# Two-layer graph attention on one core: second value product in f16 parts, biases by matmul, new instruction orders

**Profile.** The page is one execution under the profiler, slowest core; times in us unless marked ns, Lnnn a source line. Parts: engine busy times, 40 slices in busy tenths (PEclk is TensorE's granted clock), DMA queues, the critical chain, the costliest instruction groups (busy, mean ns, idle before and its releaser), DMA issues.

```text
span 1898.9 us, 54590 instructions
## 1 busy us (share of the span) xinstructions
PE 1839.2 (97%) x21129; PEld 1374.6 (72%) x21129; DVE 1704.8 (90%) x4013; ACT 1787.4 (94%) x4372; POOL 1306.0 (69%) x1576
## 2 busy tenths in 40 slices
PE   2699999999999999999999999999999999999997
PEld 1377777777777777777777777777777777777776
DVE  7899999999999999999999999999999999999984
ACT  4899999999999999999999999999999999999993
POOL 4576776776776776776776776776776776776762
PEclk9899999999999999999999999999999999999999
DMA  3556657666666656666656666666656666656653
GB/s 123 109 109 132 132 118 131 133 118 135 130 122 130 131 122 129 135 119 131 132 120 134 129 123 131 129 123 131 132 120 130 133 120 132 130 121 128 131 110 72
DMA packets 753889, 237.31 MB, mean 125 GB/s; under 512 B 717536, under 2 KB 752864, under 8 KB 753632
## 3 DMA queue, kind: packets, MB, share of 16 engines
q1 hardware_dynamic: 753632, 233.83, 60.9%
HBM read 31.61 MB, written 25.17 MB: 30 GB/s over the span
## 4 chain that ended last, share of the span: by engine, by line
PE 93%; DVE 3%; DMA 1%; ACT 1%; issue 1%; POOL 0%; SPq 0%; POOLq 0%; DVEq 0%
PE ps L688 14%; PE ps L691 13%; PE ps L689 13%; PE ps L725 9%; PE ps L741 6%; PE ps L793 4%; PE ps L754 4%; PE ps L707 3%; PE ps L710 3%; PE ps L704 3%; PE ps L786 3%; PE ps L783 3%; PE ps L780 3%; PE ps L738 2%; PE ps L756 2%; PE ps L683 2%
## 5 line engine op out<-in xcount | busy, mean ns | idle before, releaser
L326 POOL TENSOR_TENSOR eh<-fexp,hq 128x384 f32<-128x384 f32 x128 | 208.8, 1632 | 228.2 <-DVE fexp L579 228.2
L371 ACT ACTIVATE lk<-lk,mx 128x128 f32<-128x128 f32 x1024 | 312.1, 394 | 0.0
L688 PE MATMUL ps<-whi,h0T 128*128 128x384 f16 x768 | 254.2, 332 | 10.7 <-DMA h0T<-h0n 10.7
L689 PE MATMUL ps<-wlo,h0T 128*128 128x384 f16 x768 | 253.1, 330 | 0.0
L333 POOL TENSOR_TENSOR h0n<-h,h0n 128x384 f16<-128x384 f32 x128 | 117.3, 917 | 182.2 <-ACT h0n L417 182.2
L412 ACT ACTIVATE p<-ps,mx 128x128 f32<-128x128 f32 x768 | 212.8, 391 | 1.8 <-DVE mx L566 1.8
L527 DVE SCALAR_TENSOR_TENSOR qkT<-ps,inv,qkb 128x768 f32<-128x768 f32 x128 | 130.2, 1017 | 86.0 <-PE ps L710 86.0
L725 PE MATMUL ps<-vp,p1T 128*128 128x65 f32 x1536 | 196.0, 277 | 0.9 <-ACT p1T L439 0.9
L725 PEld LDWEIGHTS ps<-vp,p1T 128*128 128x128 f32 x1536 | 181.3, 192 | 1.3 <-ACT p1T L439 1.1
L427 ACT ACTIVATE lk<-lk,mx 128x128 f32<-128x128 f32 x512 | 169.3, 450 | 5.7 <-DVE mx L613 5.7
L691 PE MATMUL ps<-whi,h0T 128*128 128x384 f16 x768 | 169.1, 330 | 0.0
(11 more groups left out here) (162 smaller groups left out, 6698.6 us busy)
## 6 DMA issues: line engine op xcount, KB each, us to landing
xin<-in_x SPq DMA_DIRECT2D x128, 192.0 KB, 2.8
out_x<-res SPq DMA_DIRECT2D x128, 192.0 KB, 2.3
rows_d<-sdT SPq DMA_DIRECT2D x384, 2.0 KB
adj<-in_adj SPq DMA_DIRECT2D x16, 128.0 KB, 2.6
h0T<-h0n SPq DMA_TRANSPOSE x128, 2.7
p0Tb<-p0m SPq DMA_TRANSPOSE x128, 2.8
p0Ta<-p0n SPq DMA_TRANSPOSE x128, 4.1
h1T<-h1n SPq DMA_TRANSPOSE x128, 2.8
```

The costliest lines, as they stand in the source:

```text
L326: nc.gpsimd.tensor_tensor(eh[:, g % 2, :], fexp[:, g % 2, :], hq[:, g % 4, :], ALU.subtract).then_inc(s["eh"], 1)
L371: last = nc.scalar.activation(lk[:, g % 3, h, :], lk[:, g % 3, h, :], ACT.Exp, bias=mx0[:, g % 2, h:h + 1])
L688: mm(dst, xT[:, 0, c, :], whi[:, w, c, :], start=(c == 0), stop=False)
L689: mm(dst, xT[:, 0, c, :], wlo[:, w, c, :], start=False, stop=False)
```

**Timings so far.**

| | before |
|---|---|
| time, median of 3 runs (lowest to highest) | 1902.46 us (1902.26 to 1902.99) |
| time of the profiled execution | 1901.18 us |
| its span | 1898.9 us |
| TensorE matmuls, busy | 1839.2 us (97%) |
| VectorE, busy | 1704.8 us (90%) |
| ScalarE, busy | 1787.4 us (94%) |
| GpSimd, busy | 1306.0 us (69%) |
| chain that ended last | TensorE 93%, VectorE 3%, DMA 1%, ScalarE 1%, issue 1% |
| granted TensorE clock, mean | 0.993 |

**Task.**

```python
h = relu(layernorm(x))                       # [128, 128, 384]
# layer 1: 12 heads of 32
hh = einsum('bnd,ade->bane', h, W);  th = tanh(hh)
attn = leaky_relu(th @ w_src + swap(th @ w_dst), 0.2)
attn = softmax(where(adj, attn, -999.0))
feat = elu(merge_heads(attn @ hh + b))
gate = sigmoid(h @ H_w.T + H_b)
x = x + gate * feat + (1 - gate) * h
# layer 2: 6 heads of 64
h = relu(layernorm(x))
q, k, v = heads(h @ Wq + bq), heads(h @ Wk + bk), heads(h @ Wv + bv)
probs = softmax(q @ k.T / 8 + where(adj, 0, -9e15))
x = x + merge_heads(probs @ v) @ Wf + bf
```

**Patch.**

- The second attention's values (`vp`) and turned probabilities (`p1T`) are held as a high and a low f16 part. ScalarE writes the high parts, VectorE the low parts, out of PSUM. The value product becomes three f16 matmuls for each head.
- The biases of the gate and of the output projection are split into three bf16 parts during the setup and added by one more matmul each (`sel_b` times `hb3` or `fb3`) ahead of the projection. VectorE's `gb` operation and GpSimd's `x1b` operation go; the gate's tanh reads PSUM.
- The high part of the context (`cxn`) is written by GpSimd instead of ScalarE.
- `sdn` has 96 columns in place of 120, written by two VectorE operations in place of four; the target rows are laid flat by one DMA.
- The order of all engines, the PSUM banks, and the distance in steps between stages are chosen anew.

```diff
-        B_G, B_HH, B_SD, B_ZZ, B_PV0, B_QK = 1, 0, 4, 5, 5, 6
-        B_V, B_S, B_P1T, B_PV1, B_O = 4, 2, 2, 4, 5
+        B_G, B_HH, B_SD, B_ZZ, B_PV0, B_QK = 3, 4, 0, 5, 1, 2
+        B_V, B_S, B_P1T, B_PV1, B_O = 4, 5, 0, 0, 2
...
-        vp = sb("vp", [P, 3, HEADS, DH + 1])
+        vp = sb("vp", [P, 3, 2, HEADS, DH + 1], F16)
-        p1T = sb("p1T", [P, 2, HP, KC, N])
+        p1T = sb("p1T", [P, 2, 2, HP, KC, N], F16)
...
 # SyncE
-                    for n in range(3):
-                        sp.dma_start(rows_d[32 * n + 24:32 * n + 26, g % 2],
-                                     sdT[96 + 2 * AB * n:96 + 2 * AB * (n + 1), g % 2, :]).then_inc(dst_flat[g % 2], 16)
+                    sp.dma_start(rows_d[9:96:16, g % 2], sdT[0:96:4, g % 2, :]).then_inc(dst_flat[g % 2], 16)
...
 # GpSimd
-                    nc.gpsimd.tensor_tensor(x1b[:, g % 4, :], x1[:, g % 4, :], bfr[:], ALU.add).then_inc(s["x1b"], 1)
+                    nc.gpsimd.tensor_copy(cxn[:, g % 2, 0], cx[:, g % 2, :]).then_inc(s["cx_hi"], 1)
...
 # ScalarE
-                    nc.scalar.copy(cxn[:, g % 2, 0], cx[:, g % 2, :]).then_inc(s["cx_hi"], 1)
-                    nc.scalar.activation(gb[:, g % 4, :], gb[:, g % 4, :], ACT.Tanh, scale=0.5).then_inc(s["tg"], 1)
+                    nc.scalar.activation(gb[:, g % 4, :], ps[:, B_G, 0:D], ACT.Tanh, scale=fac[:, W_G:W_G + 1]).then_inc(s["tg"], 1)
-                    nc.scalar.copy(p1T[:, g % 2], two_banks(B_P1T, KC)).then_inc(s["p1T"], 1)
+                    nc.scalar.mul(p1T[:, g % 2, 0], two_banks(B_P1T, KC), PS).then_inc(s["p1_hi"], 1)
-                    nc.scalar.mul(vp[:, g % 3, :, 0:DH], ps[:, B_V, 0:D].rearrange("p (h e) -> p h e", e=DH),
-                                  fac[:, W_V:W_V + 1]).then_inc(s["v"], 1)
+                    nc.scalar.mul(vp[:, g % 3, 0, :, 0:DH], ps[:, B_V, 0:D].rearrange("p (h e) -> p h e", e=DH),
+                                  fac[:, W_V:W_V + 1]).then_inc(s["v_hi"], 1)
...
 # VectorE
-                    nc.vector.scalar_tensor_tensor(gb[:, g % 4, :], ps[:, B_G, 0:D], inv[:, W_G:W_G + 1], hbr[:], ALU.mult,
-                                                   ALU.add).then_inc(s["gb"], 1)
+                    nc.vector.scalar_tensor_tensor(p1T[:, g % 2, 1], two_banks(B_P1T, KC), PS, p1T[:, g % 2, 0], ALU.mult,
+                                                   ALU.subtract).then_inc(s["p1_lo"], 1)
+                    nc.vector.scalar_tensor_tensor(vp[:, g % 3, 1, :, 0:DH], ps[:, B_V, 0:D].rearrange("p (h e) -> p h e", e=DH), fac[:, W_V:W_V + 1], vp[:, g % 3, 0, :, 0:DH], ALU.mult,
+                                                   ALU.subtract).then_inc(s["v_lo"], 1)
...
 # TensorE
+                if bias is not None:
+                    mm(dst, sel_b[:], bias[:], start=True, stop=False)
-                        last = mm(ps[:, B_PV1, h * (DH + 1):(h + 1) * (DH + 1)], p1T[:, g % 2, h % 2, h // 2, :], vp[:, g % 3, h, :],
-                                  start=True, stop=True)
+                        last = values_of(ps[:, B_PV1, h * (DH + 1):(h + 1) * (DH + 1)], p1T[:, g % 2, :, h % 2, h // 2, :], vp[:, g % 3, :, h, :])
```

More of the change, by code:

```diff
@@ L25, with program @@
 S_TOP = 2.0 ** 9
-W_H, W_G, W_Q, W_K, W_V, W_F, V0, V1, S_DS = range(9)
-def program(nc, x, adj, W, b, w_src, w_dst, HwT, H_b, Wq, bq, Wk, bk, Wv, bv, Wf, bf, out):
+W_H, W_G, W_Q, W_K, W_V, W_F, V0, V1, S_DS, M_GB, M_BF, M_BV = range(12)
+def program(nc, x, adj, W, b, w_src, w_dst, HwT, H_b, Hb_c, Wq, bq, Wk, bk, Wv, bv, Wf, bf, bf_c, out):
     NB, N, D = x.shape
@@ L69, in program @@
         bvc = sb("bvc", [P, KC])
-        bfr = sb("bfr", [P, D])
         b0r = sb("b0r", [P, E])
-        hbr = sb("hbr", [P, D])
+        sel_b = sb("sel_b", [96, P], BF16)
+        hb3 = sb("hb3", [96, D], BF16)
+        split_rest = sb("split_rest", [96, D])
+        part = sb("part", [96, D], BF16)
+        fb3 = sb("fb3", [96, D], BF16)
+        mcol = sb("mcol", [P, 2, KC])
         w_ds = sb("w_ds", [P, 2, D])
@@ L162, in w32 @@
             return flat.rearrange("p (c n) -> p c n", n=D)
-        w_loaded = [sem(f"w_loaded{i}") for i in range(14)]
+        w_loaded = [sem(f"w_loaded{i}") for i in range(16)]
         setup_pool = sem("setup_pool")
@@ L288, in _ @@
             nc.gpsimd.memset(tops[:, W_Q:W_Q + 1], W_TOP * SCALE).then_inc(consts_set, 1)
+            nc.gpsimd.memset(sel_b[:], 0.0).then_inc(consts_set, 1)
+            pool.wait_ge(consts_set, 13)
+            for n in range(3):
+                nc.gpsimd.affine_select(out=sel_b[:], in_=sel_b[:], compare_op=ALU.not_equal, fill=1.0, base=-32 * n,
+                                        pattern=[[0, P]], channel_multiplier=1).then_inc(consts_set, 1)
+                pool.wait_ge(consts_set, 14 + n)
             for m in (identb, identh, rows_d, sdn):
@@ L293, in _ @@
             pool.wait_ge(setup_pool, 4)
-            nc.gpsimd.memset(src_ones, 1.0).then_inc(setup_pool, 1)
+            for i in range(2):
+                nc.gpsimd.memset(sd_ones(i), 1.0).then_inc(setup_pool, 1)
             nc.gpsimd.memset(hp[:, :, 0], 1.0).then_inc(setup_pool, 1)
             nc.gpsimd.memset(hp[:, :, 1], 0.0).then_inc(setup_pool, 1)
-            nc.gpsimd.memset(vp[:], 1.0).then_inc(setup_pool, 1)
-            pool.wait_ge(setup_pool, 10)
-            count = 10
+            nc.gpsimd.memset(vp[:, :, 0], 1.0).then_inc(setup_pool, 1)
+            nc.gpsimd.memset(vp[:, :, 1], 0.0).then_inc(setup_pool, 1)
+            pool.wait_ge(setup_pool, 12)
+            count = 12
             for m in (identb, identh):
@@ L310, in _, with step, three_parts @@
                 pool.wait_ge(setup_pool, count)
+            parts_made = 0
+            FIRST = 0
+            def step(instruction):
+                nonlocal parts_made
+                parts_made += 1
+                instruction.then_inc(bias_part, 1)
+                pool.wait_ge(bias_part, parts_made)
+            def three_parts(row, parts, a, b, done):
+                step(nc.gpsimd.tensor_scalar(row, row, a, b, ALU.mult, ALU.mult))
+                step(nc.gpsimd.tensor_copy(parts[:], row[0:96]))
+                step(nc.gpsimd.tensor_tensor(rest, row[0:96], parts[:], ALU.subtract))
+                step(nc.gpsimd.tensor_copy(part[64:96], rest[64:96]))
+                step(nc.gpsimd.tensor_copy(parts[32:64], rest[32:64]))
+                nc.gpsimd.tensor_tensor(parts[64:96], rest[64:96], part[64:96], ALU.subtract).then_inc(bias_split, 1)
+                pool.wait_ge(bias_split, done)
@@ L317, in body @@
+                if 0 <= t - 1 < NB:
+                    g = t - 1
                     after(pool, "ve0", g)
                     nc.gpsimd.tensor_tensor(rstd[0][:, g % 2, :], ve[0][:, g % 2, :], mhalf[:], ALU.pow).then_inc(s["rstd0"], 1)
-                if 0 <= t - 5 < NB:
-                    g = t - 5
+                if 0 <= t - 3 < NB:
+                    g = t - 3
+                    nc.gpsimd.tensor_scalar(hq[:, g % 4, :], h0[:, g % 3, :], 1.0 / HS, 1.0, ALU.mult, ALU.add).then_inc(s["hq"], 1)
@@ L368, in body @@
                     g = t - 3
+                    after(act, "p0b", g)
+                    nc.scalar.copy(p0m[:, g % 2, 0], lk[:, g % 3, 2 * AB:A, :]).then_inc(s["p0Tb_hi"], 1)
                     after(act, "mx0s", g)
@@ L374, in body @@
                     g = t - 5
+                    after(act, "nmr1", g)
+                    nc.scalar.activation(h1[:, g % 2, :], x1[:, g % 6, :], ACT.Relu, bias=nmr[1][:, g % 2, :],
+                                         scale=rstd[1][:, g % 2, :]).then_inc(s["h1"], 1)
+                if 0 <= t - 1 < NB:
+                    g = t - 1
+                    after(act, "H_mm", g)
+                    nc.scalar.activation(th[:, g % 2, :], ps[:, B_HH, 0:D], ACT.Tanh,
+                                         scale=inv[:, W_H:W_H + 1]).then_inc(s["th"], 1)
+                if 0 <= t - 5 < NB:
+                    g = t - 5
                     after(act, "h1", g)
                     nc.scalar.copy(h1n[:, g % 2, 0], h1[:, g % 2, :]).then_inc(s["h1_hi"], 1)
+                if 0 <= t - 2 < NB:
+                    g = t - 2
+                    after(act, "sdT_mm", g)
+                    nc.scalar.copy(sdT[:, g % 2, :], sdT_bank).then_inc(s["sdT"], 1)
                 if 0 <= t - 3 < NB:
@@ L479, in _ @@
             for m in range(6):
+                if m == 3:
+                    dve.wait_ge(w_loaded[9], 16)
+                    dve.wait_ge(w_loaded[14], 16)
+                    dve.wait_ge(w_loaded[15], 16)
+                    nc.vector.tensor_reduce(wmax[:, M_BV:M_BV + 1], bvc[:], AX_X, ALU.max, apply_absolute_value=True)
+                    nc.vector.tensor_reduce(wmax[:, M_GB:M_GB + 1], mcol[:, 0, :], AX_X, ALU.max, apply_absolute_value=True)
+                    chain(ts(mcol[:, 1, :], mcol[:, 1, :], -1.0, None, ALU.add))
```

(147 more changed lines are left out.)

478 lines of the change are left out of this document (188 added, 290 removed).

**Predicted.** VectorE was to take the bound over from TensorE at 13.95 us a graph: 128 x 13.95 + 76 us start and end + 4 us around the span = 1866 us, range 1843 to 1893 us.

**Effect.** New time over old: 0.9845, so faster.

The kernel after the change takes 1872.74 us (median of four runs, 1870.86 to 1874.35), against 1902.36 us in the same measurement before. The ratio is 0.9845 with a 95% interval of 0.9828 to 0.9862: faster by 1.5%, or 29.6 us. The profiled execution took 1870.86 us, with a span of 1868.9 us.

A forecast was written before the change was run, and what follows sets the result against it.

The forecast's parts named there:

- TensorE's sum: TensorE's step in the steady part: minus 1.37 us f32 product, plus 0.5 and 0.34 us, falls 0.53 us to 13.7 us.
- VectorE takes the bound over, with TensorE just behind it: Steady part: VectorE at 13.9 us a graph passes TensorE's 13.7 us; 13.95 us a graph expected.
- VectorE's 13.9 us a step: VectorE's load per graph: 13.3 us with setup counted in, plus 1.02 us low part, minus about 0.4 us key-row operations.
- the low part of the turned probabilities: New VectorE operation, 128x768 out of PSUM like the query and key copy, put at 1.02 us a graph.
- Start and end I leave as they are: Time outside the 128 steps, at the kernel's start and end: 76 us, taken as unchanged.
- The rival that was named: VectorE still waits 86 us for TensorE at the query and key copy: 1945 us; slower overall was given 0.10.

**Why the predicted time held although one of its reasons did not.**

The main cause of the outcome: TensorE sets the step before and after the change, and the f16 value product took 0.81 us off it (0.56 in place of 1.37 us), of which the two bias passes gave 0.34 us back. With the value product alone put back to f32, the step grew from 13.75 to 14.53 us and the kernel took 1961.1 us instead of 1872.7 us. Against 1902.4 us before, the time fell by 29.6 us and not by the 60 us of 128 x 0.47 us, because late steps, start and end took the rest back.

- TensorE's sum was right. The prediction took 0.5 us for the 18 f16 matmuls, from the pace of others in f16, and 0.17 us for each bias pass, and came to a step of 13.7 us; measured are 0.56 us, 0.17 us, and 13.75 us in 95 of 127 steps.
- "VectorE takes the bound over, with TensorE just behind it" was wrong: TensorE kept the bound. The term that was mis-sized is VectorE's 13.9 us a step; measured are 13.4 us. Half of the error is the setup: 1704.8 us divided by 128 counts the setup as part of the steps, while in the middle of the run VectorE was busy for 1559.35 of 1700 us, 13.1 us a step and not 13.3. Another 0.15 us is the low part of the turned probabilities: the prediction had 1.02 us for it, it lasts 0.95 us on the page, and it holds VectorE for only 0.87 us, since the next operation begins before its printed end. About 0.1 us is left without a name. With both low parts left out, VectorE was busy for 91% instead of 97% of the time, and the commonest step remained 13.75 us.
- "Start and end I leave as they are" was wrong by 19 us. The prediction put 76 us there; after the change, 1868.9 - 128 x 13.86 = 95 us lie outside the steps. Of TensorE's additional idle time 5 us are in the first 100 us and 11 us behind 1800 us. In the start, TensorE's wait for VectorE's setup grew from 17.5 to 23.0 us, and VectorE waits there for 5.1 us for a column of the output bias that only the new kernel loads: the bias passes have a price in the setup that the prediction put at nothing. This was read from the traces, not tried by itself.
- Late steps were not foreseen as such: 27 steps add 13.8 us, nearly all at transposing DMAs that land late; why they do is open. They are in the mean of 13.86 us.
- The two errors nearly cancel: a step of 13.86 instead of 13.95 us is 128 x 0.09 = 12 us less, start and end are 19 us more, and 1866 + 7 us is the 1873 us measured (these terms are of the profiled execution, which took 1870.9 us with 2 us around its span where the prediction had 4). So the closeness is in part luck. TensorE's step of 13.7 us, which was the right bound, would by the prediction's own start and end have given 128 x 13.7 + 80 = 1834 us, 39 us too low: 14 us of that are late steps, 19 us start and end, and 6 us the 0.05 us a step. VectorE's mis-sized step stood in for them.
- The rival that was named, VectorE still waiting 86 us for TensorE at the query and key copy, did not come: that wait fell to 9.3 us, because VectorE's new work filled it; with both low parts left out it was 42.5 us again.

How near the other engines stand was shown by taking the bias passes off TensorE: the kernel became slower, 1895.6 us, since VectorE's small addition then met a running GpSimd operation in about every second step (0.87 in place of 0.16 us) and ScalarE, which needs its result, waited for it for 38.4 us in all instead of 4.2 us. With that addition left out and a small cast rewritten so that neither waits, the same kernel took 1854.3 us.

**What to carry to other kernels.**

A short f32 matmul on the engine that sets the pace is worth splitting into f16 parts when the other engines can take the splitting; price the others from their busy time in the steady stretch, and new operations by the distance to the next start, not by their printed duration. When the steps of a trace repeat to 0.01 us at the sum of one engine's work, that engine sets the pace, whatever the busy shares of the others say. Where three engines stand within 3% of each other, taking work off the slowest can shift the phase between the others and lose time, so a gain is to be expected only down to the next engine, and its small operations are to be read one by one.

**What the runs showed of the hardware.**

- VectorE's cast of 24 elements took 0.20 us on average after the change, and 0.90 us where it started while a GpSimd operation ran, with the gate bias on VectorE (108 of 128 times). Its addition of a constant to 4 elements took 0.16 and, behind a GpSimd operation, 0.87 us. The profile shows the hold as part of the instruction's duration: with the gate bias on VectorE the engine reads as 99% busy in the middle (1383.23 of 1400 us), though some 0.6 us of each step, 0.80 less 0.20 us of the cast, were a wait.
- Whether the hold occurs depended on a lead of about 0.1 us: after the change VectorE's two small operations start just ahead of GpSimd's, and 2 of the 128 additions were held. Removing 0.33 us from TensorE's step, by leaving out the two bias passes, let GpSimd come first in about every second step, and 60 were held.
- A reduction over one element, which does the work of the cast, took 0.17 us and showed no such hold: in the kernel with the gate bias on VectorE 111 of the 128 pairs of them ran wholly within a GpSimd operation, and no pair took more than 0.25 us.
